# Projection stage: two of a chunk's four layernorm applications on ScalarE, two on VectorE

**Trace summary.** How to read it: one execution, slowest core, us unless ns; L and a number is a source line. 1 busy time by engine, 2 the same in 40 slices (tenths; PEclk the granted TensorE clock), 3 DMA queues, 4 the chain that set the end, 5 groups by cost and what they waited for, 6 DMA issues and landing times.

```text
span 510.4 us, 14120 instructions
## 1 busy us (share of the span) xinstructions
PE 434.0 (85%) x4502; PEld 331.6 (65%) x4502; DVE 316.8 (62%) x1111; ACT 308.4 (60%) x890; POOL 305.7 (60%) x312
## 2 busy tenths in 40 slices
PE   3887899999999999999999957069978868979980
PEld 2554566666666666666666647059878868969870
DVE  3897457778788888878888968024443443334440
ACT  2777798888888888888898838014323313323330
POOL 4457724424484755828568176708677686668684
PEclk9999899999999999999999997569999999989996
DMA  4349100000010010101101022915454444535452
GB/s 134 109 127 296 48 1 2 22 3 22 14 48 6 29 37 18 48 0 33 32 17 49 9 77 83 134 41 78 59 70 59 60 54 60 77 45 69 67 61 26
DMA packets 43857, 28.34 MB, mean 56 GB/s; under 512 B 4256, under 2 KB 40736, under 8 KB 43824
## 3 DMA queue, kind: packets, MB, share of 16 engines
q0 software_dynamic: 13312, 9.68, 14.6%
q1 hardware_dynamic: 30512, 18.25, 14.2%
HBM read 14.26 MB, written 13.65 MB: 55 GB/s over the span
## 4 chain that ended last, share of the span: by engine, by line
PE 51%; issue 18%; DMA 11%; POOL 7%; DVE 6%; ACT 3%; POOLq 2%; SPq 0%; DVEq 0%; ACTq 0%
PE bank L1002 13%; PE bank L990 12%; PE bank L980 11%; DMA out<-probs,ids 8%; PE bank L976 6%; POOL out L449 6%; PE bank L1017 2%; DMA records<-record,places 2%; PE bank L1010 1%; POOL records L381 1%; DVE rows_sb L614 1%; PE bank L1019 1%; PE bank L1120 1%; PE bank L937 1%; POOLq L441 1%
## 5 line engine op out<-in xcount | busy, mean ns | idle before, releaser
L505 ACT ACTIVATE probs<-bank,nmax 128x128 f32<-128x128 f32 x512 | 143.8, 396 | 23.0 <-DVE nmax L652 23.0
L449 POOL DMA_INDIRECT out<-probs,ids x75 | 117.4, 1565 | 57.1 <-issue 40.9
L586 ACT ACTIVATE rows_sb<-bank 128x384 f32<-128x384 f32 x100 | 49.0, 490 | 127.8 <-PE bank L1120 125.6
L652 DVE TENSOR_REDUCE nmax<-bank 128x4 f32<-128x512 f32 x128 | 83.0, 686 | 38.0 <-PE bank L980 35.1
L381 POOL DMA_INDIRECT records<-record,places x64 | 63.4, 990 | 50.3 <-DVE places L775 34.6
L1129 PE MATMUL bank<-KT,rows_sb 128*128 128x128 f32 x600 | 74.9, 278 | 7.4 <-DVE probs L909 6.9
L528 ACT COPY probsT<-bank 128x512 f32<-128x512 f32 x128 | 75.7, 619 | 7.6 <-PE bank L990 6.0
L1129 PEld LDWEIGHTS bank<-KT,rows_sb 128*128 128x128 f32 x600 | 69.9, 192 | 10.8 <-DVE probs L909 8.7
L990 PE MATMUL bank<-ident,probs 128*128 128x128 f32 x512 | 71.0, 282 | 0.0
L990 PEld LDWEIGHTS bank<-ident,probs 128*128 128x128 f32 x512 | 55.8, 142 | 17.9 <-issue 17.9
L980 PE MATMUL bank<-Kx,Qx 32*128 32x512 f32 x384 | 61.8, 425 | 0.0
(11 more groups left out here) (159 smaller groups left out, 627.6 us busy)
## 6 DMA issues: line engine op xcount, KB each, us to landing
w_raw<-records SPq DMA_DIRECT2D x26, 205.5 KB
x_all<-in_x SPq DMA_DIRECT2D x8, 256.0 KB, 2.8
rows_sb<-in_ctx SPq DMA_DIRECT2D x8, 256.0 KB, 3.1
down_raw<-in_L_ffn_expert_down SPq DMA_DIRECT2D x1, 2048.0 KB, 16.7
out<-x_all SPq DMA_DIRECT2D x8, 256.0 KB, 2.3
records<-pad_rec SPq DMA_DIRECT2D x8, 205.5 KB, 5.9
out<-probs,ids POOLq DMA_INDIRECT x75, 3.3
records<-record,places POOLq DMA_INDIRECT x64, 2.4
```

The costliest lines, as they stand in the source:

```text
L449: nc.gpsimd.indirect_dma_start(out[:, :], bass.IndirectOffsetOnAxis(ids[:, part:part + 1].bitcast(U32), 0), y[:, part, :], None, compute_o ...
L505: e = nc.scalar.activation(probs[:, p, h], bank[g][:, (h - HG * g) * P:(h - HG * g + 1) * P], ACT.Exp, bias=nmax[:, p, h:h + 1])
L652: nc.vector.tensor_reduce(nmax[:, p, HG * g:HG * g + HG], bank[g][:].rearrange("p (h k) -> p h k", h=HG), AX.X, ALU.max, negate=True).then ...
```

**Starting point.**

| what | value |
|---|---|
| time, median of 3 runs | 512.87 us (512.83 to 514.8) |
| time of the profiled execution | 512.33 us |
| its span | 510.4 us |
| granted TensorE clock over the span | 0.955 |
| busy: PE / DVE / ACT / POOL | 434.0 / 316.8 / 308.4 / 305.7 us |

**Task.**

```python
def _layernorm(x, axis=-1, eps=1e-05):
    m = jnp.mean(x, axis=axis, keepdims=True)
    v = jnp.var(x, axis=axis, keepdims=True)
    return (x - m) / jnp.sqrt(v + eps)

# attention: 16 heads of 8 columns, causal, scaled by 1/sqrt(8)
q = Q @ Wq.T + bq; k = K @ Wk.T + bk; v = V @ Wv.T + bv
atten = softmax(where(mask, -1e10, einsum('bqhd,bkhd->bhqk', q, k) / sqrt(8)))
attention = einsum('bhqk,bkhv->bqhv', atten, v) @ Wo.T + bo
# ffn: softmax router, the 2 best of 8 experts, gelu(x @ up[e].T) @ down[e].T, weighted
x = x + tanh(g_xattn) * attention(_layernorm(x), ctx, ctx)
x = x + tanh(g_ffn) * ffn(_layernorm(x))
```

**Patch.** ScalarE applies the layernorm to batches 0 and 1 of a chunk, behind its two writes of K and ahead of its copy of the context. VectorE applies it to batches 2 and 3. A semaphore, `nmr_ok`, tells both that the factors are there, another, `xn_first`, tells that ScalarE's two are done; TensorE waits for it ahead of the transposes of the normalised rows, and GpSimd once behind the stage.

```diff
-CHUNK_STEPS = 8
+CHUNK_STEPS = 6
+ON_SCALAR = 2
...
+        mv_ok = sem("mv_ok"); nmr_ok = sem("nmr_ok"); xn_first = sem("xn_first"); sd_ok = sem("sd_ok"); xn_ok = sem("xn_ok")
...
             pool.wait_ge(xn_ok, NC)
+            pool.wait_ge(xn_first, NC)
...
+            def normalised_first(c, p):
+
+                act.wait_ge(nmr_ok, c + 1)
+                for j in range(ON_SCALAR):
+                    s = nc.scalar.activation(xn[:, p, j * P:(j + 1) * P], x_all[:, c * CH + j, :], ACT.Identity,
+                                             bias=nmr[:, p, j:j + 1], scale=rstd[:, p, j:j + 1])
+                s.then_inc(xn_first, 1)
...
                 nc.scalar.activation(KT[:, REST, at], bank[3][:], ACT.Identity, bias=b_col[:, 1:2]).then_inc(k_ok, 1)
                 if ahead:
+                    normalised_first(c + 1, 1 - p)
                     context_copy(c + 1, 1 - p)
...
             context_copy(0, 0)
             deviation(0, 0)
+            normalised_first(0, 0)
             normalised_copy(0, 0)
...
                 chain.wait()
-                chain.step(nc.vector.scalar_tensor_tensor(nmr[:, p], mv[:, p, :, 0], -1.0, rstd[:, p], ALU.mult, ALU.mult))
-                chain.wait()
-                for j in range(CH):
+                nc.vector.scalar_tensor_tensor(nmr[:, p], mv[:, p, :, 0], -1.0, rstd[:, p], ALU.mult, ALU.mult).then_inc(nmr_ok, 1)
+                dve.wait_ge(nmr_ok, c + 1)
+                for j in range(ON_SCALAR, CH):
...
             def normalised_transposes(c, p):
                 pe.wait_ge(xn_ok, c + 1)
+                pe.wait_ge(xn_first, c + 1)
```

More of the change, by code:

```diff
@@ L213, in flamingo_block @@
         bqs_ok = sem("bqs_ok"); warm_ok = sem("warm_ok")
-        mv_ok = sem("mv_ok"); sd_ok = sem("sd_ok"); xn_ok = sem("xn_ok")
+        mv_ok = sem("mv_ok"); nmr_ok = sem("nmr_ok"); xn_first = sem("xn_first"); sd_ok = sem("sd_ok"); xn_ok = sem("xn_ok")
         ctxT_ps = sem("ctxT_ps"); ctxT_ok = sem("ctxT_ok")
```

**Forecast.** A ScalarE-TensorE loop of 4.69 us replaces VectorE's 4.50 us pace in the projection stage: seven periods 32.8 us plus 0.8 for turns, 2.1 us more, less 0.4 at the first chunk, net 1.7, giving 514.6 us; range 512.4 to 516.2 us.

**Outcome.** Slower: a run takes 0.58% more time than it did.

| what | before | after |
|---|---|---|
| time, median of 9 runs each, side by side | 513.61 us (512.83 to 516.15) | 516.82 us (515.53 to 517.82) |
| ratio, with its 95% interval | | 1.0058 (1.0041 to 1.0076) |
| time of the profiled execution | 512.33 us | 517.52 us |
| its span | 510.4 us | 515.8 us |
| first to last K write of the stage | 31.51 us | 33.46 us |

A forecast was written before the change was run, and what follows sets the result against it.

The forecast's parts named there:

- VectorE sets the pace before, ScalarE's place does after: Projection stage: VectorE loses some 0.55 us of each 4.50 us period, but ScalarE's two operations close a loop of 4.69 us.
- The stage's length: Projection stage, first to last K write: seven periods take 33.6 us, 2.1 us more than before; net 1.7 us longer.
- the first chunk: Start of the projection stage: no K write stands ahead there, so the split saves about 0.4 us.
- the forecast period: Projection stage, K write to K write: 1.14, 0.75, 0.66 and 2.14 us sum to 4.69 us, against 4.50 before.
- two activations overlapped: ScalarE's two layernorm operations in each chunk: 0.49 us each alone, about 0.75 us together when overlapped.
- the turns of the loop bodies: Where a loop body turns, TensorE's issue of up to 0.40 us now adds at three places, some 0.8 us in all.
- The later stages only shift: Stages behind the projections: they start later but take no longer, so the net 1.7 us gives 514.6 us.
- The strongest way to the other side: Projection stage: activations cost under 0.5 us, turns stay hidden, VectorE no longer stalls beside GpSimd; periods 4.3 us, about 511.2 us.

**Why the time was 3.0 us longer, and what the prediction had right.**

**The main cause is a loop between ScalarE and TensorE.** ScalarE's two layernorm operations stand behind its K writes of a chunk and ahead of its context copy of the next; TensorE can neither transpose the next chunk's rows nor start its V product before they are done, and the next K write waits for that V and K product. A period takes 4.78 us so, against 4.50 before, and the stage 1.95 us more from its first to its last K write, the larger part of the 3.0 us. With ScalarE's two operations left out and VectorE still doing only two (half the rows are then wrong), it takes 4.16 us and the kernel 0.9939 of the time of before. With them kept in place for a tile that nobody reads, and VectorE doing four, it takes 4.74 us and the kernel 1.0068. No run put the two operations elsewhere in ScalarE's order, so what another place would give isn't measured.

- **VectorE sets the pace before, ScalarE's place does after: right.** The prediction said that VectorE's chain is relieved but that a longer loop closes. VectorE's wait for the square root went from 1.4 us between 19 and 44 us to 9.1 us, and TensorE's transposes waited 5.0 us for ScalarE's rows.
- **The stage's length: near, from terms that missed both ways, so partly by luck.** Forecast 2.1 us more from first to last K write, less 0.4 us for the first chunk, net 1.7. Measured 1.95 us more (33.46 and 33.44 us in two profiles, against 31.51, 31.51 and 31.50). At the first chunk TensorE waited 2.19 us for the normalised rows in place of 2.34, in both profiles of the change and all three of the kernel before, so the split saves 0.15 us there and not 0.4; net 1.8 us, 0.35%. That the last K write came 48.11 - 46.37 = 1.74 us later in the first pair of profiles says less, because the first K write itself starts anywhere from 14.35 to 14.86 us in three profiles of the kernel before and at 14.65 and 15.01 in two of the change. Inside the stage, the forecast period was 4.69 us and it took 4.78: two activations overlapped cost 0.87 us and not 0.75, reaching the transposes another 0.14, while V followed the transposes by 0.48 us and not 0.66. Of the 0.8 us for the turns of the loop bodies little was there: the two periods at a turn inside the loop take 4.94 and 4.91 us, 0.3 us more together than 4.78 each, and the last two take 4.62 and 4.67 and give that back, so that all seven sum to 33.46, which is 7 x 4.78.
- **"The later stages only shift": this is the step that failed.** The forecast put nothing for the stages behind the projections. The first measurement gave 3.0 us, 1.2 us over the stage's 1.8. In its profile the same attention work, first scores to first centred batch, took 20.3 us in place of 18.8, and TensorE ran at 1.2 GHz for 10.2 us of it and not for 3.4. Two more executions of the unchanged kernel had 3.4 us and 10.2 us of low clock and took 18.4 and 20.6 us for that work, so such a stretch comes without the change too, and these 1.5 us can't be put down to the change for certain. The change measured a second time gave 1.0039 (1.0018 to 1.0060), or 2.0 us, close to the stage's 1.8.
- **The range was too narrow.** It ended at 516.2 us and the time was 516.82. The kernel before itself moved from a median of 512.87 us of 3 runs to 513.61 of 9, and single executions of it span 512.2 to 517.0 on one chip; a forecast that rests on three runs has to leave room for that. By the second measurement, 2.0 us, the change would have been within the range.
- **The strongest way to the other side** didn't come. It counted on the two activations costing under 0.5 us, on VectorE no longer stalling beside GpSimd and on periods of 4.3 us. The pair cost 0.87 us. The stall moved to another of VectorE's operations, off the path; only with ScalarE's operations gone did periods of 4.16 us appear.

What stays open: whether a longer stage makes the long stretch of low clock likelier. The three profiles with a period of 4.74 or 4.78 us and an unfilled pause all had 10.2 us of it, the kernel before 3.4, 3.4 and 10.2. The clocks of the unprofiled executions lean that way. Beside the second measurement the change's mean granted clock was 0.9517 over 12 executions and the kernel before's 0.9548 over 23, which comes to some 50 us and 46 us at the low level. With ScalarE's two operations kept for a tile that nobody reads it was 0.9484 over 10 against 0.9528 over 31, some 53 us and 48 us. At about 0.2 us of time for 1 us at the low level (worked out in the last section) that is some 0.7 and 1 us, an estimate; the two times lie 0.2 and 1.8 us above what their stages account for. But filling TensorE's pause before attention with two spare matmuls shortened the stretch to 6.8 us in the one profile taken and left the time within 0.1%, so no run shows that shortening it pays.

The interval of the first measurement, 1.0041 to 1.0076, doesn't reach the stage's 1.0035, so at least some 0.3 us of it (0.0006 x 513.6) has no shown cause. The profiled execution's further 2.0 us behind attention isn't the change's either, as far as can be seen: the part behind the last centred batch took 208.6 us there, but 205.5 in the change's second profile and 205.0 to 206.6 in three of the kernel before. The late landing in it took 10.9 and 8.8 us in the two profiles of the change and 7.3 to 8.5 in those three.

**What to carry to other kernels.**

Work taken off the engine that sets the pace has to be placed where the engine that takes it isn't already on a loop with a third: look for what stands behind the new operations in that engine's order, here the context copy and TensorE's next products, and sum that loop before counting the relief. A second path of equal length may hide behind the first, so that removing the wait which the profile shows gives nothing (4.74 us against 4.78). And where a stage's gain or loss is a few microseconds, compare the stage's own milestones in two profiles, because the executions differ by as much in stages that the change doesn't touch.

**What the runs showed of the hardware.**

Two executions of the same unchanged kernel kept TensorE at 1.2 GHz for 3.4 us and for 10.2 us at the start of attention; the clock fell at about 54.4 us in one and at 50.8 us in the other, read in slices of 1 us. Up to the earlier fall TensorE had done the same in both: a pause of 2.07 us and then the first scores, at 48.78 and 48.74 us. Among 23 executions of the kernel before on one chip (510.3 to 514.8 us), the time at the low level, worked out as 2 x (1 - mean granted clock) x span, ranged from 37 to 51 us, and this time and the execution's length rise together (correlation 0.73), about 0.2 us of time for 1 us at the low level.

Two of VectorE's small operations stretched when GpSimd subtracted beside them, and the change moved the stretch from one to the other. Before, the timeline of GpSimd and VectorE:

```profile
26.89 1.27 POOL L364 TENSOR_TENSOR QT<-QT  x1 [0.37 <-ACT QT L484]
27.05 1.14 DVE L605 TENSOR_SCALAR mv<-mv 128x4 f32<-128x4 f32 x1
```

The addition of 128x4 elements took 1.14 us and ended with the subtraction (28.19 and 28.16); free of it, it takes 0.17. After:

```profile
28.29 1.27 POOL L365 TENSOR_TENSOR QT<-QT  x1 [1.09 <-ACT QT L495]
...
28.64 0.18 DVE L621 RECIPROCAL rstd<-sd 128x4 f32<-128x4 f32 x1 [1.37 <-ACT sd L468]
28.86 0.71 DVE L623 SCALAR_TENSOR_TENSOR nmr<-mv,rstd 128x4 f32<-128x4 f32 x1
```

The same addition now takes 0.17 us in the median of its eight, and the product for the factors takes 0.71 in the median, where it took 0.16 before. Not every operation is held up: the reciprocal of the same factors ran at 28.64 us, beside the same subtraction, in its usual 0.18 us. The Trainium skill, in "SBUF — State Buffer", section "SBUF: two separate sides", says that VectorE and GpSimd share one pair of ports under an exclusive lock, which VectorE needs when its operation runs in a two-port mode or has two inputs in SBUF, and that whoever comes second waits for the whole instruction. The product of mean and reciprocal has two such inputs, and its trace agrees: it ended at 29.57 us, with the subtraction at 29.56. The addition has one and a constant; it ended with the subtraction too, and no row shows in which mode it ran.

"Perfetto Trace Analysis" of the Trainium skill, section "Optimizing Scalar/DVE Operations", says that offloading from a saturated VectorE to ScalarE may make sense. Between 24 and 44 us VectorE was busy for 4.54 to 4.58 us of every 5, and the offload still lost: one of ScalarE's operations took 0.49 us against VectorE's 0.34, and the pair stood in a loop with TensorE. The measurement decides.
